# Routed layer on one core: the last two tiles' slot-list scatters gated on a column load, with places and entries in two buffers

**Profile.** One profiled execution on the slowest core, in us unless ns is written; L12 is line 12 of the kernel. 1 busy time (PEld: TensorE's weight loads), 2 busy tenths in 40 slices (PEclk: granted clock), 3 DMA queues, 4 the chain that ended last, 5 costly groups with the idle time before them and its releaser, 6 DMA issues.

```text
span 1889.0 us, 26140 instructions
## 1 busy us (share of the span) xinstructions
PE 1865.0 (99%) x8861; PEld 1534.4 (81%) x8861; DVE 1284.0 (68%) x2663; ACT 656.0 (35%) x1322; POOL 285.4 (15%) x254
## 2 busy tenths in 40 slices
PE   9999999999999999999999999999999989999998
PEld 6888888888888888888888888788887868788886
DVE  6999899865555554556356466566467565699997
ACT  5777776522221121123112222212223322334442
POOL 0000000000000000000001011011020230488884
PEclk9999999999999999999999999999999989999999
DMA  5213212420220111025012532422346876688886
GB/s 197 86 51 110 57 35 89 168 106 1 90 90 28 51 67 59 9 93 179 30 67 79 125 69 79 147 69 79 124 113 222 269 208 222 201 160 154 154 152 95
DMA packets 89228, 206.92 MB, mean 110 GB/s; under 512 B 9803, under 2 KB 26476, under 8 KB 82138
## 3 DMA queue, kind: packets, MB, share of 16 engines
q1 hardware_dynamic: 65530, 144.73, 23.3%
q0 software_dynamic: 23568, 60.51, 15.1%
HBM read 127.13 MB, written 80.51 MB: 110 GB/s over the span
## 4 chain that ended last, share of the span: by engine, by line
PE 79%; POOL 8%; DVE 5%; issue 4%; DMA 3%; ACT 0%; POOLq 0%; SPq 0%; DVEq 0%; ACTq 0%
PE bank L732 13%; PE bank L734 13%; PE bank L733 13%; PE bank L737 11%; PE bank L739 11%; PE bank L738 11%; POOL out L692 5%; POOL rows_t L682 3%; DMA r_t<-residual 1%; DMA out<-o_t,ids_t 1%; PE bank L808 1%; PE bank L767 1%; PE bank L797 1%; PE bank L801 1%; PE bank L754 1%
## 5 line engine op out<-in xcount | busy, mean ns | idle before, releaser
L732 PE MATMUL bank<-x_hi,w_blk 128*128 128x512 f32 x1024 | 402.7, 393 | 0.0
L734 PE MATMUL bank<-x_hi,w_blk 128*128 128x512 f32 x1024 | 399.2, 390 | 0.0
L733 PE MATMUL bank<-x_lo,w_blk 128*128 128x512 f32 x1024 | 398.8, 389 | 0.0
L1711 DVE TENSOR_TENSOR s_t<-act_t,bank 128x512 f32<-128x512 f32 x128 | 87.9, 687 | 266.4 <-PE bank L734 266.1
L1309 ACT ACTIVATE s_hi<-s_t 128x512 fp32r<-128x512 f32 x128 | 80.9, 632 | 427.1 <-DVE s_t L1711 427.1
L734 PEld LDWEIGHTS bank<-x_hi,w_blk 128*128 128x128 f32 x1024 | 192.3, 188 | 40.5
L733 PEld LDWEIGHTS bank<-x_lo,w_blk 128*128 128x128 f32 x1024 | 192.5, 188 | 38.6
L732 PEld LDWEIGHTS bank<-x_hi,w_blk 128*128 128x128 f32 x1024 | 192.4, 188 | 38.4
L737 PE MATMUL bank<-w_blk,s_hi 128*128 128x512 f32 x512 | 200.2, 391 | 0.0
L739 PE MATMUL bank<-w_blk,s_lo 128*128 128x512 f32 x512 | 199.7, 390 | 0.0
L738 PE MATMUL bank<-w_blk,s_hi 128*128 128x512 f32 x512 | 199.5, 390 | 0.0
(11 more groups left out here) (288 smaller groups left out, 3450.0 us busy)
## 6 DMA issues: line engine op xcount, KB each, us to landing
x_t<-y_scratch SPq DMA_DIRECT2D x16, 1024.0 KB, 5.5
residual<-r_t SPq DMA_DIRECT2D x16, 1024.0 KB, 4.4
columns<-hT SPq DMA_DIRECT2D x16, 1024.0 KB, 6.9
xs<-columns SPq DMA_DIRECT2D x16, 1024.0 KB, 8.0
r_t<-residual SPq DMA_DIRECT2D x15, 1024.0 KB, 5.8
raw<-w_swi POOLq DMA_DIRECT2D x16, 768.0 KB, 4.5
y_scratch<-y_t SPq DMA_DIRECT2D x32, 256.0 KB, 2.6
r_t<-x_tok SPq DMA_DIRECT2D x8, 1024.0 KB, 5.5
```

Of the source, the lines that this page charges most:

```text
L732: nc.tensor.matmul(dst, w[:, 0, col:col + P], rhs_hi, start=start, stop=False)
L733: nc.tensor.matmul(dst, w[:, 0, col:col + P], rhs_lo, start=False, stop=False)
L734: return nc.tensor.matmul(dst, w[:, 1, col:col + P], rhs_hi, start=False, stop=stop)
L1711: nc.vector.tensor_tensor(s_t[:, s % 2, :], act_t[:, s % 2, :], bank[4 + (2 * s + 1) % 3][:, :], ALU.mult).then_inc(f.s_ok, 1)
```

**Starting point.**

| what | value |
|---|---|
| median of 3 runs | 1887.6 us (1885.86 to 1888.81) |
| the profiled execution's own time | 1890.79 us |
| its span | 1889.0 us |
| PE busy | 1865.0 us, 99% |
| DVE busy | 1284.0 us, 68% |
| ACT busy | 656.0 us, 35% |
| POOL busy | 285.4 us, 15% |
| mean granted clock of TensorE | 0.996 of full speed |
| scatters of the slot list (POOL L647) | 64, 63.0 us busy, 984 ns each |
| chain that ended last | PE 79%, POOL 8%, DVE 5%, issue 4%, DMA 3% |

**Computes.**

```python
def _L0_ffn_ref(x, gate_w, w1, b1, w2, b2, shared_w1, shared_b1, shared_w2, shared_b2):
    xf = x.reshape(-1, D)                                  # 4096 tokens, D = 512
    logits = xf @ gate_w                                   # 8 experts
    top_logits, top_idx = jax.lax.top_k(logits, 2)
    top_gates = jax.nn.softmax(top_logits, axis=-1)
    gates = jnp.sum(jax.nn.one_hot(top_idx, E, dtype=xf.dtype) * top_gates[..., None], axis=1)
    h = gelu(jnp.einsum('nd,edh->neh', xf, w1) + b1)
    out_e = jnp.einsum('neh,ehd->ned', h, w2) + b2
    routed = jnp.einsum('ne,ned->nd', gates, out_e)
    shared = gelu(xf @ shared_w1 + shared_b1) @ shared_w2 + shared_b2
    return (routed + shared).reshape(B, S, D)
...
x = x + gb * _L0_ffn_ref(h, ...)
```

**Patch.** Before it scatters the lists of tiles 6 and 7, GpSimd also waits until a half of a tile's columns has landed: half 8 (the first of tile 4) for tile 6, half 10 (the first of tile 5) for tile 7. `pos` and `pay` get two buffers each, and the semaphore of the scatters becomes two, so that VectorE's places of a tile wait for the scatters of the tile two before it, and no longer for those of the one before. One semaphore (`tb_in`) is folded into another (`b_in`).

```diff
-        pos = sm("pos", [P, NSUB * 2], U32)
+        pos = [sm(f"pos{i}", [P, NSUB * 2], U32) for i in range(2)]
...
-        pay = sm("pay", [P, NSUB, 2, 2])
+        pay = [sm(f"pay{i}", [P, NSUB, 2, 2]) for i in range(2)]
...
-        lst_st = sem("lst_st")
-        b_in, tb_in, gs_in = sem("b_in"), sem("tb_in"), sem("gs_in")
+        lst_st = [sem("lst_st0"), sem("lst_st1")]
+        b_in, gs_in = sem("b_in"), sem("gs_in")
...
             def to_lists(u):
                 pool.wait_ge(n2.pos_ok, u + 1)
+                if u >= LAST - 1:
+
+                    k, n = half_at(8 if u == LAST - 1 else 10)
+                    pool.wait_ge(xs_in[k], 16 * (n + 1))
                 if u == 0:
                     pool.wait_ge(pad_st, 32)
                 for s in range(NSUB):
                     for k in range(2):
                         pool.indirect_dma_start(
-                            list_dram, bass.IndirectOffsetOnAxis(ap=pos[:, 2 * s + k:2 * s + k + 1], axis=0),
-                            pay[:, s, k, :], None).then_inc(lst_st, 16)
+                            list_dram, bass.IndirectOffsetOnAxis(ap=pos[u % 2][:, 2 * s + k:2 * s + k + 1], axis=0),
+                            pay[u % 2][:, s, k, :], None).then_inc(lst_st[u % 2], 16)
...
-            pool.wait_ge(lst_st, 16 * 2 * NSUB * NT)
+            for k in range(2):
+                pool.wait_ge(lst_st[k], 16 * NSUB * NT)
...
-                if u > 0:
-                    dve.wait_ge(lst_st, 16 * 2 * NSUB * u)
+                if u > 1:
+                    dve.wait_ge(lst_st[u % 2], 16 * 2 * NSUB * (u // 2))
...
-                nc.vector.tensor_copy(pos[:, :], at_.rearrange("p s k -> p (s k)")).then_inc(n2.pos_ok, 1)
+                nc.vector.tensor_copy(pos[u % 2][:, :], at_.rearrange("p s k -> p (s k)")).then_inc(n2.pos_ok, 1)
```

More of the change, by code:

```diff
@@ L588, in _ @@
                     gates_out(LAST)
-                    sp.dma_start(due_t[:, :, :], dues.rearrange("p (k j) -> p k j", k=3)).then_inc(tb_in, 16)
+                    sp.dma_start(due_t[:, :, :], dues.rearrange("p (k j) -> p k j", k=3)).then_inc(b_in, 16)
                 if t == 3:
@@ L603, in _ @@
                     half_left(2 * LAST - 2)
+                    sp.wait_ge(b_in, 32)
                     sp.dma_start(b1r_t[:, :], b1r).then_inc(b_in, 16)
@@ L1844, in positions @@
                     then(nc.vector.reduce_sum(at_[:, :, k], eq[:, :, :], axis=AX_X))
-                    nc.vector.tensor_copy(pay[:, :, k, 0], ids)
-                    then(nc.vector.tensor_scalar(pay[:, :, k, 1], th[:, :], 0.5 if k == 0 else -0.5, 0.5, ALU.mult,
+                    nc.vector.tensor_copy(pay[u % 2][:, :, k, 0], ids)
+                    then(nc.vector.tensor_scalar(pay[u % 2][:, :, k, 1], th[:, :], 0.5 if k == 0 else -0.5, 0.5, ALU.mult,
                                                  ALU.add))
-                nc.vector.tensor_copy(pos[:, :], at_.rearrange("p s k -> p (s k)")).then_inc(n2.pos_ok, 1)
+                nc.vector.tensor_copy(pos[u % 2][:, :], at_.rearrange("p s k -> p (s k)")).then_inc(n2.pos_ok, 1)
             def gates(u):
@@ L1854, in gates @@
                 for k, onehot in enumerate((top1, top2)):
-                    gate = pay[:, :, k, 1:2].broadcast_to([P, NSUB, E])
+                    gate = pay[u % 2][:, :, k, 1:2].broadcast_to([P, NSUB, E])
                     then(nc.vector.tensor_tensor(onehot[:, :, :], onehot[:, :, :], gate, ALU.mult))
@@ L1931, in order_of_additions @@
             def order_of_additions():
-                dve.wait_ge(tb_in, 16)
+                dve.wait_ge(b_in, 32)
                 first, last = [b_x[0:1, (2 + k) * P:(2 + k) * P + NSLOT] for k in range(2)]
@@ L2151, in slot_o @@
                                                in1=gb_row[j % 2][:, :], op0=ALU.mult, op1=ALU.mult).then_inc(rt.o_ok, 1)
-            dve.wait_ge(b_in, 32)
+            dve.wait_ge(b_in, 48)
             e_0, e_1 = expert(0), expert(1)
```

**Effect.** Slower: a run takes 0.92% more time than it did.

The changed kernel took 1905.64 us (median of 4 runs, 1903.60 to 1912.54) and the kernel before 1888.20 us (median of 4, 1885.86 to 1894.07). The ratio is 1.0092 with a 95% interval of 1.0073 to 1.0110: 17.4 us slower, where 1891 us was forecast.

A forecast was written before the change was run, and what follows sets the result against it. TensorE was taken to bound the shared pass. Its 9 us of waits for `s_lo` go, but 9 + 2 + about 1.5 us come back, giving near 1891 us, with a range of 1882 to 1899.

The forecast's parts named there:

- the residual loads: VectorE's 23.9 us of waits for residual loads go once scatters wait, and with them TensorE's 9.0 us for `s_lo`.
- the tables are what brings the time back: Tables behind tile 7's scatters come about 12 us later; the 9.0 us won return as a wait for them.
- when tile 7's gate opens: Half 10, whose landing opens tile 7's gate, is issued near 1519 to 1523 us and lands at about 1530.
- may hold SyncE's half 10 still longer: Piece 6, over 10 us later and ahead of ScalarE's gates, may delay half 10's issue; no size given.
- The term of 8.4 us: Half 10's load of columns on SyncE lands 8.4 us after its issue.
- how fast the tables land: `tab_c` begins 6 us after the first table's issue, an estimate for a quieter queue, against 15.8 us before.
- piece 6's own wait: Piece 6, behind tile 6's scatters, moves by over 10 us; ScalarE takes it in order; no TensorE wait sized.
- The likeliest case: Whole kernel: 9 us less, 9 + 2 + about 1.5 us more, near 1891 us; chance of slower 0.45.
- The double buffers: Two buffers each for `pos` and `pay` remove no visible wait.

The follow-up runs named there:

- eight traces: One profiled execution each of the kernel before, the changed kernel and six variants with gates removed or loads fetched ahead; spans 1884.6 to 1910.7 us.

**Why the prediction was right in direction and wrong in size.**

**Main cause.** The change made the kernel slower because the two gates hold not only the eight scatters behind each, but every load that stands after them in GpSimd's in-order program: piece 6 of the experts' weights, then the four small tables and piece 8. With both gates the kernel took 1905.64 us against 1888.20 (ratio 1.0092, interval 1.0073 to 1.0110). With both gates kept and pieces 6 to 9 and the tables fetched ahead of the held scatters it took 1886.57 us (0.9999, 0.9989 to 1.0009). With the gate of tile 6 alone it took 1891.10 us (ratio 1.0023), with that of tile 7 alone 1899.74 us (1.0063); together 0.86%, near the 0.92% of both.

**Right in part: the residual loads.** The prediction said that the loads would land in time once the scatters wait, and that 9.0 us of TensorE's waits would go by it. TensorE's earlier waits of 2.46 and 5.05 us are absent after the change, but only the first of the two can have gone in the predicted way. Tile 2's residual landed 10.2 us after its issue with tile 6's scatters held, 14.9 us before. Tile 3's took 18.4 us, 17.9 before: the held scatters of tile 6 were still being issued when it was, and pieces 6 and 7 followed 2 us later. VectorE did not wait for it because TensorE, held by piece 6, came still later; that this stall went was luck, and no gain. With the gate of tile 7 alone, when nothing of GpSimd's was issued from 1512 to 1532 us, tile 3's residual took 9.3 us and TensorE did not wait.

That scatters beside a load are what slows it is not shown. In the eight traces, loads of these two residuals that were issued after scatters had begun took 14.9 to 20.9 us, also where the last scatter came some 2 us behind the issue, and the others 9.1 to 11.7 us. But in the kernel with the gate of tile 7 alone, tile 6's scatters began 0.4 us behind the issue of tile 2's residual and ran beside all of it, and it took 9.6 us. The Trainium skill, "DMA: Bandwidth & Descriptors", section "Queues, rings and completion order", says that each DMA engine takes turns between the queues that have work for it, a packet at a time. The 14.9 us with the scatters against 10.2 without them go with such sharing, the 9.6 us beside scatters do not show it, and no run here separates the scatters from the other loads.

**Right: the tables are what brings the time back.** The prediction said that the time won would return as VectorE's wait for the tables behind tile 7's scatters. It did: VectorE waited 19.78 us for them, and TensorE 17.42 us for the `s_lo` behind it. With only the tables fetched ahead of those scatters the kernel took 1893.46 us instead of 1905.64.

**The step that failed: when tile 7's gate opens.** The prediction had the load of half 10, which opens this gate, issued near 1519 to 1523 us and landed at 1530. It was issued at 1533.73 and landed at 1540.4. The sentence that piece 6 "may hold SyncE's half 10 still longer" named the path and gave it no term. ScalarE waits for piece 6 ahead of its gates, SyncE's load of the next gates waits for those, and half 10 comes after it. With the gate of tile 7 alone half 10 was issued at 1521.83, inside the range of the prediction. The term of 8.4 us from issue to landing, a median of 13 loads of columns, did not hold for this one either: in the trace of before half 10 itself took 20.8 us. After the change it was issued late and took 6.7 us, with the gate of tile 7 alone 10.1, and with piece 6 fetched ahead of tile 6's scatters it was issued at 1519.20 and took 16.6, so that it landed at 1535.8 and not at 1530.

**Mis-sized: how fast the tables land.** The sum took 6 us from the first table's issue to `tab_c`, in place of the 15.8 us measured before, on the thought that the queue would be quieter once the scatters were out of the loads' way. It was 15.1 us (1551.21 to 1566.33). The tables still stand behind eight scatters, and two weight pieces are issued within 2 us of them. In all eight traces the last of the tables landed 8.6 to 13.7 us after its issue. This term was 9 us too small, and no row supported it. In the trace of before the last table was issued at 1530.41 and landed 13.7 us later, at 1544.1, and VectorE came to `tab_c` at 1544.50: there was no wait, but the 15.8 us held no slack either. The Trainium skill, "Perfetto Trace Analysis", section "DMA Instruction — SWDGE (GPSIMD)", says that the end of such an instruction in the profile is the end of descriptor generation and not of the transfer. The trace agrees: the last table's row on GpSimd is 0.56 us long, and the table landed 13.1 us after its issue.

**Left out of the sum: piece 6's own wait.** The prediction saw piece 6 move by over 10 us and that ScalarE takes it in order, and gave TensorE no wait for it. It moved by 16.1 us (1502.94 to 1519.02), ScalarE waited 17.76 us and TensorE 11.42 us. With the gate of tile 6 alone this wait is there by itself, 10.95 us, and the kernel took 1891.10 us. Beside the second gate it adds little: with both gates kept and piece 6 fetched ahead of tile 6's scatters the wait fell to 2.70 us, but the kernel still took 1904.28 us.

**How the terms add.** The likeliest case had 9 us won and 12.5 lost. Measured in the trace: 9.0 us of waits became 30.1, of which 11.4 are piece 6 and 17.4 the tables; 21.1 us more, in a profiled execution that was the longest of its four, and 17.4 us in the medians. The two mis-sized terms are 11 us of half 10's landing and 9 us of the tables: together they put `tab_c` at 1566.33 instead of the 1546 to 1547 of the prediction. Compared with before, `tab_c` began 21.8 us later and the span is 21.7 us longer; with the gate of tile 7 alone the two numbers are 10.0 and 9.4 us. TensorE's wait for piece 6 does not come on top of this: held by it, TensorE reached tile 4 at 1540.6 us instead of 1531.3 and waited the less there for the tables.

**The double buffers.** The prediction said that they remove no visible wait. Without the gates, the kernel with the two buffers took 1888.37 us, 1.0008 of before with an interval from 0.9997 to 1.0019: no difference that can be measured.

**Not settled.** With all loads fetched ahead the trace shows only 4.3 us of TensorE's waits against 9.0 before, but the medians are equal (1886.57 and 1885.80 us). The trace of the kernel before is not from those runs, and its waits may be shorter there. A kernel with the loads ahead and the scatters exactly where the change puts them was not tried. How much of the loss goes through piece 6 when both gates are there also stays open: fetching it early gives 1.4 us in the medians (1905.64 and 1904.28), but the two profiled executions differ by 7.4 us, and that of the changed kernel was 6.9 us above its median.

**What to carry to other kernels.**

A wait put ahead of an instruction holds the rest of that engine's program: here the gate ahead of tile 6's scatters moved the fetch of piece 6 by 16.1 us. Before delaying a transfer that nobody is waiting for, list what stands behind it in the issuing engine's order, find who consumes each of those items and how much slack it has, and follow each delay through the other engines' programs until it ends or comes back to the gate itself. Here a gate on a load delayed, through three engines, the load that opened the next gate. And take a landing time from the load in question, not from a median of its kind (here 8.4 us, where this load took 20.8), and keep it in the sum until there is a row that says it will change.

**What the runs showed that I had not expected.**

Four tables of 0.5 to 35.5 KB took 9.8 to 13.1 us from issue to landing in the changed kernel. This is the view of the DMA issues from 1541 to 1570 us (KB each, median us to landing):

```profile
jota_t<-jota POOLq DMA_DIRECT2D x1, 35.5 KB, 10.1
thr_t<-thr POOLq DMA_DIRECT2D x1, 16.0 KB, 10.6
jcol<-jcol_in POOLq DMA_DIRECT2D x1, 0.5 KB, 9.8
steps_t<-steps POOLq DMA_DIRECT2D x1, 8.0 KB, 13.1
```

The size made no difference to be seen: the 0.5 KB table took as long as the 35.5 KB one. In the kernel with the tables ahead of tile 7's scatters and behind those of tile 6 they took 13.0 to 13.7 us. What they have in common is the scatters ahead of them on the same queue and megabyte loads on the other; how much of the time is due to either was not measured.
